# Attention scores from stacked K and Q, projected one group ahead, in a language-model tower on one core

### What does this kernel compute?

```python
deq = (clip(round(weight / scale + zero_point), qmin, qmax) - zero_point) * scale   # scale from min and max of the table
h = layernorm(deq[ids] + base_pe) * gamma + beta
z = layernorm(h)
q, k, v = z @ Wq.T + bq, z @ Wk.T + bk, z @ Wv.T + bv          # 16 heads, 16 columns each
attn = softmax(where(mask, q @ k.T / 4, -10000)) + 1e-9        # causal, 128 x 128 for each head
h = h + (attn @ v) @ Wo.T + bo
x = layernorm(h)
w, i = top_k(softmax(x @ router), 6)
out = h + sum_e w_e * ((silu(x @ w_gate[e]) * (x @ w_up[e])) @ w_down[e]) + shared_ffn(x)
```

### What was edited?

K and Q get a pipeline stage of their own. The steps now carry a fifth group `p` between `e` and `a`: it is projected (K in slot 0 into `b_pt`, Q in slot 1 into `b_ct`), and its K and Q go to DRAM and come back in a stacked layout. In it, the three products of the high and low parts lie beneath each other on 96 partitions, a pair of heads at a time, so that a score step is the mask and two matmuls of 256 columns, in place of the mask and three of 512. Two of the eight copies of the transposed probabilities move from VectorE to ScalarE, and VectorE takes the rest of its work in another order within a slot. `rsm`, `wparts`, `pick`, `sel`, `rT`, `wT` and `lT` are padded with zeros to 128 partitions or columns, `hb` has two buffers, and `z` is transposed in slot 12 into `b_pt`.

```diff
+PAIRS = HEADS // 2
+TERMS = ((0, 0), (0, 1), (1, 0))
...
-        zT, qT = pair("zT", [P, KT, GT]), pair("qT", [P, KT, GT])
-        kT = early_view(2, GS, KT, SEQ)
-
-        kbd = sb("kbd", [P, 2, GS, KT, HT, SEQ], F32R)
+        zT = pair("zT", [P, KT, GT])
+        qT = sb("qT", [P, 2, KT, GT], F32R)
+        kT = early_view(2, KT, GT)
+
+        q_st = sb("q_st", [P, PAIRS, GT], F32R)
+        k_st = sb("k_st", [P, PAIRS, 2, GT], F32R)
+        q_rows = nc.dram_tensor("q_rows", (2, KT, P, GT), F32, kind="Internal").ap()
+        k_rows = nc.dram_tensor("k_rows", (2, KT, P, GT), F32, kind="Internal").ap()
...
-            for a in range(3, groups - 2):
-                step(a + 1, a, a - 1, a - 2)
...
+            for p in range(3, groups - 2):
+                step(p + 1, p, p - 1, p - 2, p - 3, p % 2)
...
-            def step(e, a, f, c):
+            def step(e, p, a, f, c, odd):
+                if p is not None:
+                    if later(p):
+                        sp.wait_ge(st_ready, at(p - 1, STACK, STACK))
+                    sp.wait_ge(k_ready, at(p, KT, KT))
+                    sp.dma_start(k_rows.rearrange("c t p n -> p (c t) n"),
+                                 kT.rearrange("p c t n -> p (c t) n")).then_inc(k_out, 16)
+                    sp.wait_ge(q_ready, at(p, KT, KT))
+                    sp.dma_start(q_rows.rearrange("c t p n -> p (c t) n"),
+                                 qT[:].bitcast(F32).rearrange("p c t n -> p (c t) n")).then_inc(q_out, 16)
...
-                    sp.wait_ge(k_ready, at(e, KT, KT))
-                    if later(e):
-                        sp.wait_ge(s_done, at(e - 1, STEPS, STEPS))
-                    for j in range(HT):
-                        sp.dma_start(kbd[DK * j:DK * j + DK, :, :, :, j, :].bitcast(F32).rearrange("p c s t n -> p (c s t) n"),
-                                     kT[DK * j:DK * j + DK].rearrange("p c s t n -> p (c s t) n")).then_inc(kbd_ready, 16)
+                if p is not None:
+
+                    if later(p):
+                        sp.wait_ge(s_done, at(p - 1, STEPS, STEPS))
+                    sp.wait_ge(k_out, at(p, 16, 16))
+                    for i, (_, part) in enumerate(TERMS):
+                        for b in range(2):
+                            r = 2 * DK * i + DK * b
+                            sp.dma_start(k_st[r:r + DK, :, b, :].bitcast(F32),
+                                         k_rows[part].rearrange("t (u b r) n -> b r (t u) n", b=2, r=DK)[b]).then_inc(st_ready, 16)
+                    sp.wait_ge(q_out, at(p, 16, 16))
+                    for i, (part, _) in enumerate(TERMS):
+                        r = 2 * DK * i
+                        sp.dma_start(q_st[r:r + 2 * DK].bitcast(F32),
+                                     q_rows[part].rearrange("t (u r) n -> r (t u) n", r=2 * DK)).then_inc(st_ready, 16)
...
             def scores(a, q):
                 s, c = divmod(q, QUADS)
                 if q == 0:
-                    pe.wait_ge(q_ready, at(a, KT, KT))
-                    pe.wait_ge(kbd_ready, at(a, KBD, KBD))
+                    pe.wait_ge(st_ready, at(a, STACK, STACK))
...
                 pe.matmul(b_s[q % 2][:], ident_b[:], mask_b[:].unsqueeze(1).broadcast_to([P, 4, P]), start=True, stop=False)
-                t, heads = c // 2, slice(c % 2 * 4, c % 2 * 4 + 4)
-                m = passes(b_s[q % 2][:], [x[:, t, SEQ * s:SEQ * s + SEQ] for x in qT],
-                           [kbd[:, part, s, t, heads, :].rearrange("p j n -> p (j n)") for part in range(2)], start=False)
+                for i in range(2):
+                    m = pe.matmul(b_s[q % 2][:, GT * i:GT * i + GT], q_st[:, 2 * c + i, SEQ * s:SEQ * s + SEQ],
+                                  k_st[:, 2 * c + i, :, SEQ * s:SEQ * s + SEQ], start=False, stop=(i == 1))
                 m.then_inc(s_done, 1)
...
-                            project(1, b_s[1]).then_inc(k_done, 1)
...
-                    if e is not None and t == 9:
-                        project(0, b_s[0]).then_inc(q_done, 1)
...
+                    if p is not None and t == 0:
+                        pe.wait_ge(zT_ready, at(p, 1, 1))
+                        project(1, b_pt).then_inc(k_done, 1)
+                    if p is not None and t == 1:
+                        if f is not None:
+                            pe.wait_ge(vs_ready, at(f, 1, 1))
+                        project(0, b_ct).then_inc(q_done, 1)
+                    if e is not None and t == 12:
+                        pe.wait_ge(z_ready, at(e, GS, GS))
+                        if later(e):
+                            pe.wait_ge(v_ready, at(e - 1, 1, 1))
+                        pose(z, b_pt).then_inc(z_posed, 1)
...
+                    if a is not None and t in (8, 9):
+                        keep_pT(act.copy, act, a, t - 2)
...
-                    if a is not None and 2 <= t < 2 + STEPS:
-                        keep_pT(a, t - 2)
...
+                    if a is not None and 2 <= t < 8:
+                        keep_pT(dve.tensor_copy, dve, a, t - 2)
...
-        pick_r = sb("pick_r", [HEADS, KT, P], F32R)
-        sel_b = sb("sel_b", [PARTS * E, E, P], BF16)
+        pick_r = sb("pick_r", [P, KT, P], F32R)
+        sel_b = sb("sel_b", [P, E, P], BF16)
```

More of the change, by code:

```diff
@@ L68, in later, with beyond @@
     return not (isinstance(g, int) and g == 0)
+def beyond(g, n):
+    return not (isinstance(g, int) and g < n)
 def build(nc, ids, table, base_pe, gamma, beta, wq, bq, wk, bk, wv, bv, wo, bo,
@@ L147, in build @@
         gi = sb("gi", [P, GS], I32)
-        xe, xn, h, z, hb = (late_view(GS, D) for _ in range(5))
+        xe, xn, h, z, hb_even = (late_view(GS, D) for _ in range(5))
+        hb = [hb_even, sb("hb_odd", [P, GS, D])[:]]
         raw = xe
@@ L228, in build @@
         ROUTE = 12
-        KBD = 16 * HT
+        STACK = 16 * 3 * len(TERMS)
         W_LOADS = 16 * 28
         def bodies(step, eng):
[L235 to L238, removed]
-            for a in range(3, groups - 2):
-                step(a + 1, a, a - 1, a - 2)
[L241 to L244, removed]
+            step(0, None, None, None, None, 1)
+            step(1, 0, None, None, None, 0)
+            step(2, 1, 0, None, None, 1)
+            step(3, 2, 1, 0, None, 0)
+            for p in range(3, groups - 2):
+                step(p + 1, p, p - 1, p - 2, p - 3, p % 2)
+            step(groups - 1, groups - 2, groups - 3, groups - 4, groups - 5, groups % 2)
+            step(None, groups - 1, groups - 2, groups - 3, groups - 4, (groups - 1) % 2)
+            step(None, None, groups - 1, groups - 2, groups - 3, groups % 2)
+            step(None, None, None, groups - 1, groups - 2, (groups - 1) % 2)
+            step(None, None, None, None, groups - 1, groups % 2)
         def has_next(e):
@@ L257, in ffn_steps, with keep_pT @@
                     yield f, n
+        def keep_pT(copy, eng, a, q):
+            eng.wait_ge(p_posed, at(a, STEPS, q + 1))
+            if q >= PTS:
+                eng.wait_ge(pv_done, at(a, OCTS, (q - PTS) // 2 + 1))
+            elif later(a):
+                eng.wait_ge(pv_done, at(a - 1, OCTS, OCTS))
+            copy(pT[q % PTS].rearrange("p j n -> p (j n)"), b_pt[:]).then_inc(pT_ready, 1)
         block = ctx.enter_context(nc.Block())
@@ L374, in step @@
                             weigh(g, n)
-                    if t == 1 and has_next(e):
+                    if t == 2 and has_next(e):
                         gather(e + 1)
@@ L378, in step @@
                         rstd(f, mean3, GS, mv3, ve3, rs3, var3, rstd3, 1, slice(0, GS))
-                    if a is not None and t == 3:
-                        residual(a)
+                    if p is not None and t == 3:
+                        residual(p, odd)
                     if e is not None:
@@ L456, in high_part, with squash, step @@
                 act.activation(hh[0][:, u % HBUF, :], hw[:, u % 2, :], ACT.Copy).then_inc(h_hi, 1)
-            def step(e, a, f, c):
+            def squash(f, n):
+                act.wait_ge(gu_done, at(f, UNITS, n + 1))
+                act.activation(tn[:, n % 2, :], b_g[n % 2][:, 0:GT], ACT.Tanh, scale=0.5).then_inc(tanh_done, 1)
+            def step(e, p, a, f, c, odd):
                 for t in range(SLOTS):
@@ L480, in step @@
                         act.activation(z2T[0][:].rearrange("p t n -> p (t n)"), b_m[:], ACT.Copy).then_inc(z2T_hi, 1)
+                    if p is not None:
+                        if t == 1:
+                            act.wait_ge(k_done, at(p, 1, 1))
+                            if later(p):
+                                act.wait_ge(k_out, at(p - 1, 16, 16))
+                            for kt in range(KT):
+                                act.activation(kT[:, 0, kt, :].bitcast(F32R), b_pt[:, GT * kt:GT * kt + GT],
+                                               ACT.Identity, bias=bk_s[:, kt:kt + 1]).then_inc(k_hi, 1)
+                        if t == 2:
```

(142 more changed lines are left out.)

170 lines of the change are left out of this document (68 added, 102 removed).

### What did one profiled run look like?

The page is one execution under the profiler, slowest core; times in us unless marked ns, Lnnn a source line. Parts: engine busy times, 40 slices in busy tenths (PEclk is TensorE's granted clock), DMA queues, the critical chain, the costliest instruction groups (busy, mean ns, idle before and its releaser), DMA issues.

```text
span 3304.2 us, 72843 instructions
## 1 busy us (share of the span) xinstructions
PE 2998.6 (91%) x25346; PEld 2630.9 (80%) x25346; DVE 2553.4 (77%) x5949; ACT 1790.9 (54%) x6982; POOL 1458.5 (44%) x1938
## 2 busy tenths in 40 slices
PE   0008999999999999999999999999999999999998
PEld 0006888888888888888888888888888888888887
DVE  8986777777777777777777777777777777777774
ACT  1004565566555655565556555655565555555653
POOL 3002444445444544454445444444444444444543
PEclk9999999999999999999999999999999999999998
DMA  8741011101110111011111111111101110111010
GB/s 301 238 162 27 21 24 24 27 21 24 24 27 21 24 26 25 21 23 27 24 23 22 27 24 24 20 27 24 25 19 27 24 26 18 27 24 26 19 20 11
DMA packets 115567, 129.16 MB, mean 39 GB/s; under 512 B 13404, under 2 KB 103660, under 8 KB 115204
## 3 DMA queue, kind: packets, MB, share of 16 engines
q1 hardware_dynamic: 99488, 101.84, 13.7%
q0 software_dynamic: 6144, 16.79, 1.8%
q10 hardware_dynamic: 9572, 5.91, 0.7%
HBM read 74.15 MB, written 16.78 MB: 28 GB/s over the span
## 4 chain that ended last, share of the span: by engine, by line
PE 89%; ACT 1%; DVE 1%; issue 1%; POOL 0%; SPq 0%; DMA 0%; POOLq 0%; DVEq 0%
PE b_g L845 11%; PE b_g L847 9%; PE b_g L846 9%; PE b_pt L878 7%; PE b_s L846 5%; PE b_s L845 5%; PE b_s L847 5%; PE b_y L845 5%; PE b_y L846 5%; PE b_y L847 4%; PE b_ct L894 4%; PE b_s L864 4%; PE b_m L1014 3%; PE b_m L845 2%; PE b_ct L995 1%; PE b_m L846 1%
## 5 line engine op out<-in xcount | busy, mean ns | idle before, releaser
L443 ACT ACTIVATE early<-b_s,nm 128x128 f32<-128x128 f32 x2048 | 725.5, 367 | 344.1 <-DVE nm L635 335.7
L365 POOL TENSOR_TENSOR hh_lo<-late,hh_hi 128x256 fp32r<-128x256 f32 x640 | 475.2, 742 | 692.4 <-ACT hh_hi L456 688.8
L845 PE MATMUL b_g<-z2T_hi,gu_w_hi 128*128 128x256 f32 x2560 | 770.7, 301 | 0.0
L847 PE MATMUL b_g<-z2T_hi,gu_w_lo 128*128 128x256 f32 x2560 | 715.1, 279 | 0.0
L846 PE MATMUL b_g<-z2T_lo,gu_w_hi 128*128 128x256 f32 x2560 | 713.1, 279 | 0.0
L361 POOL TENSOR_TENSOR late<-late 128x256 f32<-128x256 f32 x512 | 398.8, 779 | 627.0 <-issue 358.5
L679 DVE SCALAR_TENSOR_TENSOR late<-late,b_g 128x256 f32<-128x256 f32 x640 | 266.0, 416 | 418.1 <-ACT late L531 410.8
L845 PEld LDWEIGHTS b_g<-z2T_hi,gu_w_hi 128*128 128x128 f32 x2560 | 483.2, 189 | 75.7 <-issue 54.7
L846 PEld LDWEIGHTS b_g<-z2T_lo,gu_w_hi 128*128 128x128 f32 x2560 | 483.8, 189 | 0.0
L847 PEld LDWEIGHTS b_g<-z2T_hi,gu_w_lo 128*128 128x128 f32 x2560 | 481.8, 188 | 0.0
L443 ACT ACTIVATION_READ_ACCUMULATOR early<-b_s,nm 128x1 f32 x2048 | 416.4, 203 | 0.0
(11 more groups left out here) (152 smaller groups left out, 7178.9 us busy)
## 6 DMA issues: line engine op xcount, KB each, us to landing
early<-in_table SPq DMA_DIRECT2D x58, 866.5 KB, 4.4
kbd<-early SPq DMA_DIRECT2D x512, 64.0 KB, 2.5
out<-late SPq DMA_DIRECT2D x64, 256.0 KB, 2.1
late<-in_table,gi POOLq DMA_INDIRECT x128, 2.9
late<-in_down ACTq DMA_DIRECT2D x1, 1024.0 KB
late<-in_gate ACTq DMA_DIRECT2D x2, 512.0 KB
late<-in_up ACTq DMA_DIRECT2D x2, 512.0 KB
late<-in_wq ACTq DMA_DIRECT2D x1, 256.0 KB
```

The source lines that it names most:

```text
L365: pool.tensor_tensor(hh[1][:, u % HBUF, :], hw[:, u % 2, :], hh[0][:, u % HBUF, :].bitcast(F32), ALU.subtract).then_inc(h_lo, 1)
L443: act.activation(pr[:, q % PRS, j, :], b_s[q % 2][:, SEQ * j:SEQ * j + SEQ], ACT.Exp, bias=nm[:, q, j:j + 1], accum_out=sm[:, s, hd:hd + 1 ...
L845: pe.matmul(dst, lhs[0], rhs[0], start=start, stop=False, **kw)
L847: return pe.matmul(dst, lhs[1], rhs[0], start=False, stop=stop, **kw)
```

### What were the times without the change?

| what | before |
| --- | --- |
| median of runs | 3303.26 us |
| the profiled execution's own time | 3306.04 us |
| its span | 3304.2 us |
| TensorE busy | 2998.6 us (91%) |
| VectorE busy | 2553.4 us (77%) |
| ScalarE busy | 1790.9 us (54%) |
| GpSimd busy | 1458.5 us (44%) |
| TensorE's share of the chain that ended last | 89% |
| HBM read, written | 74.15 MB, 16.78 MB |

### Faster or slower?

The kernel now needs 2.2% more time.

The change made the kernel slower: 3376.76 us (median of 4 runs, 3376.45 to 3377.1) against 3302.65 us for the kernel before (4 runs), a ratio of 1.0223 with a 95% interval of 1.0205 to 1.0241. TensorE did get less work, but the time went up.

The account below looks back on a forecast made before the run. The prediction took TensorE to bound the kernel: 3303 us, less 370 for the score matmuls, plus 12 for the fill step and 20 for new waits, gives about 2960 us, range 2870 to 3060 us, faster at 0.90.

Parts of the forecast that it names:

- Only removed TensorE time can shorten the steady part, and it shortens it nearly one for one until VectorE becomes the bound: Steady stretch: TensorE, busy 472.35 of 477 us, sets the time, so its 320 to 420 us saving would show nearly fully.
- The size of the saving: Score steps: two 256-column matmuls at 562 to about 750 ns replace 1379 ns, saving 630 to 815 ns over 512 steps.
- TensorE will meet some new waits: I take off 10 to 40 us.: Steady part: VectorE's free time is not all usable, so new TensorE waits take 10 to 40 us off the saving.
- VectorE's busy time, about 36 us a group: Steady group: VectorE, less two copies of 680 ns, stays below a TensorE period falling to about 42 us.
- the extra fill step: Pipeline start: the added stage costs one short fill step, about 10 to 15 us.
- The trip through DRAM: From slot 1 to the next step: about 2.5 MB a group in place of 0.5 MB, expected to hide.
- loads landing late: Stacked loads, nine DMAs, land after the next step's slot 0; 7 us a group gives about 3400 us; slower 0.08.
- The padding: Small transposes: padding with zeros adds only some microseconds.

### Why was the prediction wrong?

It was wrong in direction: 2960 us forecast, faster at 0.90; measured 3376.76 us, 2.2% slower.

**The main cause.** The change moved three pieces of VectorE's work (the first normalisation, the low part of Q, the statistics of the second layer norm) behind the gated product, VectorE's first instruction behind ScalarE's tanh in a feed-forward unit. There they lengthen a loop in which the engines wait for each other: score maximum (VectorE), exponentials and tanh (ScalarE; in slot 6 also matmuls of TensorE ahead of the tanh), gated product (VectorE), next maximum. With those three pieces put ahead of the gated product again, the changed kernel took 3302.75 us, 74 us less; that this is the time of the kernel before is chance, for a second loss was still in it (the gather, below). With the statistics alone put ahead it took 3319.31 us. In the changed kernel VectorE idles 3.16 us for the tanh of slot 6 and then makes these statistics, so that the next score maximum starts 1.85 us after the gated product in place of 0.88 us.

**"Only removed TensorE time can shorten the steady part, and it shortens it nearly one for one until VectorE becomes the bound": this step failed first.** TensorE was busy 99% of the steady stretch, but the loop beside it was almost as long. The kernel before with two of its three score passes left out, with nothing else moved, lost 2.5 us of TensorE's busy time a group and only 0.76 us of time (3255.11 us); TensorE's share of the chain that ended last fell from 89% to 46%, and over three of the eight score steps the loop took its place. So such a saving was worth about 47 us in the old order and not 320 to 420 us, and a longer loop could eat it. (The change itself takes 3.6 us off TensorE's busy time a group; what the last 1.1 us would have given in the old order was not measured.) A share of 99% says who binds; it does not say how far beneath it the next limit lies.

**The size of the saving was also wrong.** The prediction added mean durations: 586 + 397 + 396 ns for three passes, 281 ns for a matmul of 256 columns. These are times from start to end of one matmul, and matmuls overlap. The timeline of TensorE in the kernel before shows it (start us, us):

```profile
1510.57 0.28 PE L847 MATMUL b_y<-dn_w_hi,hh_lo 128*128 128x256 f32 x1
1510.68 0.28 PE L845 MATMUL b_y<-dn_w_hi,hh_hi 128*128 128x256 f32 x1
...
1511.50 0.40 PE L846 MATMUL b_s<-kbd,qT_hi 128*128 128x512 f32 x1
1511.74 0.40 PE L847 MATMUL b_s<-kbd,qT_lo 128*128 128x512 f32 x1
```

One of 256 columns starts 0.11 us after the one ahead of it and lasts 0.28 us; one of 512 columns starts 0.24 us after it and lasts 0.40 us. The saving by starts is 3 x 0.24 - 2 x 0.11 = 0.50 us a step at most, 256 us over 512 steps; the busy time fell by 226.5 us. A figure of the page before said as much: 2998.6 us of busy time over 25,346 matmuls of all shapes is 0.118 us each, not 0.28. The Trainium skill, "TensorE: Matmul & The Clock Gate", gives the two things apart. By its section "Single matmul latency" one bf16 matmul takes (398 + N)/2.4 ns, which is 273 and 379 ns for 256 and 512 columns; by "Back-to-back issue gap" one starts N/2.4 + 2.5 ns behind the other, which is 109 and 216 ns. The trace agrees with both to within about 30 ns (281 and 396, 110 and 240 ns). The second section adds that a stream of weight loads and matmuls sustains 131 ns at 512 columns; the 240 ns of this trace do not bear that out. By the gaps of the formula the saving would be an estimate of 3 x 216 - 2 x 109 = 430 ns a step, 220 us in all.

**"TensorE will meet some new waits: I take off 10 to 40 us."** The term was mis-sized: TensorE's idle time rose from 0.5 to 5.1 us a group (4.65 and 50.5 of 477 us, by the periods of 46.98 and 47.96 us), about 290 us in 63 groups. That is more than the 226.5 us of work that it lost. The prediction compared VectorE's busy time, about 36 us a group, with the period. VectorE was never the bound by its busy time (it is busy 356 of 477 us); what counts is where in a slot its work stands. The diff's new order on VectorE was read as neutral.

**The gather.** GpSimd's gather of the next group's rows of the table moved from slot 1 to slot 2, ahead of the reciprocal root that the third normalisation needs. The prediction left it out. With the three pieces put ahead and the gather in slot 1 again, the kernel took 3243.06 us, 60 us less than with the gather in slot 2. Its share in the changed kernel alone was not measured: the chain that ended last passes through it there (3% of the span), but VectorE waited only 0.4 us a group for the reciprocal root (4.1 us in ten groups).

**What held.** The first group's routing starts 10.6 us later, with the extra fill step ahead of it (10 to 15 forecast). The trip through DRAM is hidden: TensorE waited 2.7 us in all for stacked operands, though the DMA share rose from 0.12 to 0.33. The way to a slower result that the prediction named, loads landing late, did not happen. The padding and ScalarE's two copies were not tried by themselves; all of them are in the kernel of 3243.06 us, which is faster than the kernel before, so they do not undo the gain.

### What carries over to other kernels?

When an engine at 99% loses work, look for the next loop before counting the saving: leave some of that work out of the old kernel and see what the time does. In such a loop of in-order engines, work placed behind a wait is added to the loop, and the same work ahead of it fills the wait; moving a microsecond of statistics across one wait cost 57 us here, nearly its full price in 63 groups. Where another wait lies close behind, less comes back: three such pieces, 2.85 us a group, gave back 74 us until the gather was moved too. And cost matmuls by the distance of their starts, or by busy time over count, never by their mean duration.

### What did the runs show of the hardware?

The clock fall was not expected. It showed in a trial of the changed kernel with the three pieces ahead and GpSimd's gather put behind the reciprocal root and the residual, in slot 3, where it makes TensorE wait for GpSimd (3461.98 us). TensorE was busy 0.80 of 4 us there with one wait of 2.97 us; the granted clock was still 1.00 in these 4 us, 0.65 in the next 4 us and 0.92 in the 4 us behind them. In the slow part the logits' matmuls of 256 columns started 0.21 us apart, beside 0.12 us when the clock was back (the levels of 1.2 and 2.4 GHz). The kernel before, the changed kernel and its other variants, whose waits on TensorE were 1.6 us at most in the steady stretch, show 1.00. Over the whole span of the trial the granted clock was 0.962, so one misplaced wait was paid twice, as a stall and as slower matmuls behind it.
